# Eight-core attention and feed-forward kernel: five weight splits on GpSimd, one rounding step on ScalarE, and another order of steps

### Which function is being tuned?

```python
x = x + xattn0(layernorm(x), ctx)     # Q, K, V, O: 512x512 weights, 16 heads of 32
x = x + ffn0(layernorm(x))            # below
x = x + xattn1(layernorm(x), ctx, mask)
x = x + experts(layernorm(x))         # 8 experts, top 2, SwiGLU

def act_quant(x):
    scale = 127.0 / jnp.clip(jnp.max(jnp.abs(x), axis=-1, keepdims=True), 1e-05)
    return jnp.clip(jnp.round(x * scale), -128.0, 127.0) / scale
def bitlinear(x, w, b):               # w quantised to -1, 0, 1
    return act_quant(rmsnorm(x)) @ weight_quant(w).T + b
def ffn0(x):
    return bitlinear(gelu(bitlinear(x, w1, b1)), w2, b2)
```

### Which lines change?

The lo halves of O0, K1, V1, Q1 and O1 are made by GpSimd in two instructions, a multiplication by 16 in place in the raw buffer and a subtraction of the hi half. VectorE keeps K0, Q0 and V0. In the net, step Z's multiplication by gmul with the addition of the rounding constant goes from VectorE to ScalarE (Identity with scale and bias). The five listings of steps ahead of the experts, and the start of the experts', have another order; those of layer 0's attention, the net and layer 1's maxima are shown.

```diff
--- before.py
+++ after.py
@@ -85,50 +85,51 @@
...
 LAYER0_ATTENTION = """
-    S.0.0.0 means V.0.2.2 rows.0.3 w.O0 load.t1 V.0.3.1 S.0.0.1 tern.0 W.0.0.0 S.0.0.2 maskrow V.0.3.2 W.0.0.1
-    tern.1 S.0.0.3 load.t2 W.0.0.2 load.t3 V.0.3.0 S.0.1.0 load.t4 tern.2 W.0.0.3 S.0.1.1 W.0.1.0 S.0.1.2 load.t5
-    W.0.1.1 load.t6 tern.3 S.0.1.3 load.t7 tern.4 W.0.1.2 S.0.2.0 W.0.1.3 S.0.2.1 W.0.2.0 S.0.2.2 W.0.2.1 tern.5
-    S.0.2.3 mask W.0.2.2 S.0.3.0 tern.6 W.0.2.3 S.0.3.1 W.0.3.0 S.0.3.2 W.0.3.1 load.K1 S.0.3.3 W.0.3.2 tern.7
-    W.0.3.3
+    S.0.0.0 maskrow load.t0 w.O0 load.t1 load.t2 V.0.2.0 S.0.0.1 V.0.1.2 V.0.3.0 tern.0 W.0.0.0 V.0.3.1 S.0.0.2
+    V.0.2.2 rows.0.3 tern.1 S.0.0.3 W.0.0.1 load.t3 W.0.0.2 load.t4 S.0.1.0 tern.2 W.0.0.3 S.0.1.1 W.0.1.0
+    S.0.1.2 W.0.1.1 load.t5 tern.3 load.t6 load.K1 load.t7 S.0.1.3 W.0.1.2 S.0.2.0 tern.4 W.0.1.3 S.0.2.1 W.0.2.0
+    S.0.2.2 tern.5 W.0.2.1 S.0.2.3 W.0.2.2 mask S.0.3.0 load.V1 tern.6 W.0.2.3 S.0.3.1 W.0.3.0 S.0.3.2 W.0.3.1
+    S.0.3.3 W.0.3.2 W.0.3.3
 """
 
 LAYER0_NET = """
-    O.0.0 late.0 w.K1 O.0.2 O.0.1 s.norm2.0 O.0.3 s.norm2.1 n.norm2.0 K.1.0.0 C.0.0 load.V1 n.norm2.1 s.norm2.2
-    C.0.1 K.1.0.1 n.norm2.2 R.0.0 s.norm2.3 U.0.0 R.0.1 C.0.2 n.norm2.3 K.1.1.0 U.0.1 A.0.0 K.1.0.2 C.0.3 Z.0.0
-    R.0.2 K.1.1.1 b2 U.0.2 A.0.1 Z.0.1 R.0.3 K.1.1.2 G.0.0 A.0.2 U.0.3 K.1.2.1 Z.0.2 load.O1 G.0.1 s.norm1.0 w.V1
-    n.norm1.0 A.0.3 K.1.3.2 Z.0.3 load.Q1 K.1.3.0 s.norm1.1 G.0.2 K.1.2.2 s.norm1.2 n.norm1.1 n.norm1.2 G.0.3
-    s.norm1.3 w.Q1 K.1.3.1 n.norm1.3 K.1.2.0 bias.1
+    O.0.0 tern.7 O.0.2 O.0.3 O.0.1 w.K1 late.0 s.norm2.0 s.norm2.1 s.norm2.2 n.norm2.0 s.norm2.3 C.0.0 n.norm2.1
+    K.1.1.1 C.0.1 n.norm2.2 K.1.0.2 R.0.0 U.0.0 C.0.2 n.norm2.3 w.V1 K.1.0.1 R.0.1 U.0.1 A.0.0 load.O1 C.0.3
+    R.0.2 A.0.1 K.1.2.2 Z.0.0 K.1.1.0 U.0.2 b2 K.1.3.2 G.0.0 R.0.3 Z.0.1 K.1.3.0 U.0.3 A.0.2 G.0.1 Z.0.2 K.1.1.2
+    A.0.3 K.1.3.1 Z.0.3 s.norm1.0 K.1.0.0 G.0.2 s.norm1.1 n.norm1.0 load.Q1 s.norm1.2 n.norm1.1 n.norm1.2 G.0.3
+    s.norm1.3 n.norm1.3 w.Q1 K.1.2.0
 """
 
 LAYER1_MAXIMA = """
-    X.1.0 X.1.1 X.1.2 X.1.3 w.O1 V.1.1.0 Q.1.0 Q.1.3 V.1.0.0 M.1.0.0.0 M.1.0.2.0 M.1.0.0.1 Q.1.1 M.1.0.1.1
-    M.1.0.1.0 M.1.0.3.0 Q.1.2 M.1.0.2.1 V.1.1.1 M.1.0.3.1 M.1.1.2.1 rows.1.0 M.1.1.3.1 V.1.1.2 M.1.2.0.0 M.1.2.3.1
-    M.1.1.2.0 V.1.2.0 M.1.1.0.1 M.1.2.1.1 M.1.1.3.0 M.1.1.0.0 V.1.0.2 load.g0 M.1.2.3.0 M.1.1.1.0 M.1.1.1.1
-    rows.1.1 M.1.2.0.1 V.1.3.1 M.1.3.0.0 late.1 load.u0 M.1.3.3.1 M.1.2.1.0 V.1.0.1 M.1.3.2.1 M.1.3.0.1 M.1.3.2.0
-    V.1.3.0 M.1.2.2.0 M.1.2.2.1 M.1.3.3.0 V.1.3.2 M.1.3.1.1 M.1.3.1.0 V.1.2.2
+    X.1.0 bias.1 X.1.1 K.1.2.1 X.1.2 X.1.3 V.1.1.0 Q.1.0 Q.1.2 w.O1 Q.1.1 M.1.0.2.0 M.1.0.1.0 M.1.0.0.1 Q.1.3
+    load.g0 M.1.0.3.1 M.1.0.3.0 V.1.0.0 M.1.0.0.0 M.1.0.2.1 M.1.0.1.1 V.1.1.1 M.1.1.2.0 rows.1.0 M.1.2.0.1
+    M.1.1.0.1 V.1.3.1 M.1.1.3.1 M.1.1.2.1 load.u0 M.1.1.0.0 V.1.2.0 M.1.1.3.0 M.1.2.3.1 M.1.2.0.0 V.1.0.1
+    M.1.1.1.1 M.1.1.1.0 rows.1.1 M.1.2.1.0 V.1.1.2 M.1.2.2.1 M.1.3.2.1 M.1.3.0.0 late.1 V.1.0.2 M.1.2.2.0
+    M.1.3.3.0 M.1.3.1.1 V.1.2.2 M.1.3.1.0 M.1.3.2.0 M.1.3.0.1 V.1.3.0 M.1.2.3.0 load.d0 M.1.3.3.1 M.1.2.1.1
+    split.g0 split.u0 V.1.3.2
 """
...
@@ -151,6 +152,7 @@
 LOADS = [st[1] for st in STEPS if st[0] == "load" and st[1][0] != "x"]
 EXPERT_LOADS = [f"{k}{e}" for e in range(E) for k in "gud"]
 W_SLOT = {"K0": 0, "O0": 0, "Q1": 0, "V0": 1, "K1": 1, "O1": 1, "Q0": 2, "V1": 2}
+POOL_SPLITS = ("O0", "K1", "V1", "Q1", "O1")
 RING = []
 for st in STEPS:
     if st[0] in "OR" and st[1] == 0:
@@ -297,6 +299,7 @@
     XS = [st for st in STEPS if st[0] == "X"]
     x_done, xhi_made, xlo_made = count("x_done", XS), count("xhi_made", XS), count("xlo_made", XS)
     w_hi_made, w_lo_made = count("w_hi_made", W_NAMES), count("w_lo_made", W_NAMES)
+    w_scaled = count("w_scaled", [name for name in W_NAMES if name in POOL_SPLITS])
     ctxhi_made, ctx_made = count("ctxhi_made", range(NC)), count("ctx_made", range(NC))
     maxmm_done = count("maxmm_done", MAXIMA)
     max_made = count("max_made", MAXIMA)
@@ -895,6 +898,12 @@
                         act.wait_ge(gsum_made, t)
                     nc.scalar.activation(junk, g_act[:, t % 2, :], ACT.Square, accum_out=gsum[:, t:t + 1])\
                         .then_inc(gsum_made, 1)
+                elif st[0] == "Z":
+
+                    t = st[2]
+                    act.wait_ge(gmul_made, t + 1)
+                    nc.scalar.activation(g_act[:, t % 2, :], g_act[:, t % 2, :], ACT.Identity, bias=round_up[:, 0:1],
+                                         scale=gmul[:, t:t + 1]).then_inc(ground_made, 1)
                 elif st[0] == "split":
                     split_hi(st[1])
                 elif st[0] == "experts":
@@ -1104,10 +1113,6 @@
                 dve.wait_ge(gscale_made, 3 * t + 3)
                 nc.vector.scalar_tensor_tensor(gmul[:, col], grec[:, col], 127.0, grms[:, col], ALU.mult, ALU.mult)\
                     .then_inc(gmul_made, 1)
-                dve.wait_ge(gmul_made, t + 1)
-                dve.wait_ge(gsum_made, t + 1)
-                nc.vector.tensor_scalar(g_act[:, t % 2, :], g_act[:, t % 2, :], gmul[:, col], ROUND, ALU.mult, ALU.add)\
-                    .then_inc(ground_made, 1)
                 dve.wait_ge(ground_made, t + 1)
                 if t > 0:
                     after(dve, tr_done, f"G{t - 1}b")
@@ -1190,7 +1195,7 @@
                     normalise(*st[1:])
                     if st[1] == "norm2":
                         net_scales(st[2])
-                elif st[0] == "w":
+                elif st[0] == "w" and st[1] not in POOL_SPLITS:
                     name = st[1]
                     ws, cols = W_SLOT[name[:2]], weight_columns(name)
                     after(dve, w_hi_made, name)
@@ -1329,6 +1334,14 @@
                     net_bias()
                 elif st[0] == "A":
                     hidden_norm(st[2])
+                elif st[0] == "w" and st[1] in POOL_SPLITS:
+                    name = st[1]
+                    ws = W_SLOT[name]
+                    after(pool, w_hi_made, name)
+                    nc.gpsimd.tensor_scalar(slot(name), slot(name), WS, None, ALU.mult).then_inc(w_scaled.sem, 1)
+                    after(pool, w_scaled, name)
+                    nc.gpsimd.tensor_tensor(w_lo[:, ws, :, :], chunked(slot(name)), w_hi[:, ws, :, :], ALU.subtract)                        .then_inc(w_lo_made.sem, 1)
+                    after(pool, w_lo_made, name)
 
 
 def kernel(**inputs):
```

More of the change, by code:

```diff
@@ L87 @@
 LAYER0_MAXIMA = """
[L88 to L96, removed]
+    const load.c0 load.x0 s.norm0.0 ctx.0 w.K0 load.K0 s.norm0.1 w.K0first s.norm0.2 load.c1 s.norm0.3 load.Q0
+    n.norm0.0 load.c2 n.norm0.1 n.norm0.2 n.norm0.3 ctx.1 K.0.1.0 X.0.0 K.0.0.0 w.Q0 X.0.1 load.V0 load.a0
@@ new lines @@
+    K.0.0.1 X.0.2 X.0.3 ctx.2 Q.0.0 Q.0.1 K.0.0.2 M.0.0.1.1 M.0.0.1.0 w.V0 K.0.2.2 K.0.1.2 M.0.1.0.0 M.0.1.0.1
+    load.a3 V.0.1.1 abs.0 K.0.2.0 M.0.0.3.1 M.0.0.0.0 load.a1 M.0.0.0.1 K.0.3.0 M.0.0.3.0 K.0.1.1 abs.1 M.0.0.2.1
+    M.0.1.2.0 M.0.0.2.0 load.a2 Q.0.2 load.a5 Q.0.3 rows.0.0 M.0.1.2.1 M.0.1.1.0 bias.0 V.0.0.1 M.0.1.3.1 K.0.2.1
+    abs.2 M.0.2.2.1 M.0.2.3.0 K.0.3.2 load.a4 M.0.1.1.1 load.a6 M.0.2.2.0 M.0.2.0.1 K.0.3.1 V.0.2.1 M.0.1.3.0
+    M.0.2.3.1 M.0.2.1.0 V.0.0.0 abs.3 rows.0.1 M.0.2.1.1 M.0.3.0.0 M.0.3.3.0 load.a7 M.0.3.2.1 abs.4 load.x1
@@ L97 @@
+    abs.5 load.O0 V.0.3.2 M.0.2.0.0 M.0.3.1.1 rows.0.2 abs.6 M.0.3.3.1 M.0.3.0.1 abs.7 V.0.0.2 M.0.3.1.0
+    M.0.3.2.0 V.0.1.0 means
 """
 LAYER0_ATTENTION = """
-    S.0.0.0 means V.0.2.2 rows.0.3 w.O0 load.t1 V.0.3.1 S.0.0.1 tern.0 W.0.0.0 S.0.0.2 maskrow V.0.3.2 W.0.0.1
-    tern.1 S.0.0.3 load.t2 W.0.0.2 load.t3 V.0.3.0 S.0.1.0 load.t4 tern.2 W.0.0.3 S.0.1.1 W.0.1.0 S.0.1.2 load.t5
-    W.0.1.1 load.t6 tern.3 S.0.1.3 load.t7 tern.4 W.0.1.2 S.0.2.0 W.0.1.3 S.0.2.1 W.0.2.0 S.0.2.2 W.0.2.1 tern.5
@@ L121 @@
+    M.1.3.3.0 M.1.3.1.1 V.1.2.2 M.1.3.1.0 M.1.3.2.0 M.1.3.0.1 V.1.3.0 M.1.2.3.0 load.d0 M.1.3.3.1 M.1.2.1.1
+    split.g0 split.u0 V.1.3.2
 """
 LAYER1_ATTENTION = """
-    S.1.0.0 load.d0 V.1.2.1 S.1.0.1 W.1.0.0 rows.1.2 S.1.0.2 W.1.0.1 load.g1 S.1.0.3 W.1.0.2 S.1.1.0 W.1.0.3
-    S.1.1.1 split.u0 load.u1 W.1.1.0 S.1.1.2 W.1.1.1 S.1.1.3 W.1.1.2 split.g0 rows.1.3 S.1.2.0 load.u2 W.1.1.3
-    S.1.2.1 W.1.2.0 S.1.2.2 W.1.2.1 S.1.2.3 W.1.2.2 split.u1 S.1.3.0 W.1.2.3 S.1.3.1 load.g2 split.g1 W.1.3.0
@@ L127 @@
-    S.1.3.2 W.1.3.1 S.1.3.3 W.1.3.2 W.1.3.3
+    S.1.0.0 V.1.2.1 S.1.0.1 W.1.0.0 S.1.0.2 W.1.0.1 S.1.0.3 rows.1.2 W.1.0.2 S.1.1.0 W.1.0.3 S.1.1.1 W.1.1.0
+    rows.1.3 S.1.1.2 W.1.1.1 load.u1 S.1.1.3 W.1.1.2 S.1.2.0 W.1.1.3 S.1.2.1 W.1.2.0 S.1.2.2 W.1.2.1 S.1.2.3
+    split.u1 load.g1 W.1.2.2 S.1.3.0 load.g2 W.1.2.3 load.u2 S.1.3.1 W.1.3.0 split.g1 S.1.3.2 W.1.3.1 S.1.3.3
+    W.1.3.2 W.1.3.3
 """
 EXPERTS = """
-    O.1.0 s.normE.0 n.normE.0 O.1.1 O.1.3 O.1.2 experts
+    O.1.0 s.normE.0 O.1.1 O.1.3 n.normE.0 O.1.2 experts
```

### What did one profiled run look like?

How to read it: one execution, slowest core, us unless ns; L and a number is a source line. 1 busy time by engine, 2 the same in 40 slices (tenths; PEclk the granted TensorE clock), 3 DMA queues, 4 the chain that set the end, 5 groups by cost and what they waited for, 6 DMA issues and landing times.

```text
span 474.0 us, 8233 instructions; the slowest of 8 cores (455.2 to 474.0 us)
## 1 busy us (share of the span) xinstructions
PE 424.5 (90%) x3385; PEld 226.4 (48%) x3385; DVE 335.3 (71%) x453; ACT 217.0 (46%) x220; POOL 47.1 (10%) x82
## 2 busy tenths in 40 slices
PE   0767798989998997898998989999999989999997
PEld 0322343334554552344444434345555467777772
DVE  1832775886368768999997749992476778788733
ACT  3514316226879782156572621116789145244200
POOL 1513000020000000335131400000000000000000
PEclk9987899989999898999999999999999998888887
DMA  8998489994253535143248422332151699899400
GB/s 222 244 236 242 101 211 212 259 281 174 76 177 117 177 99 196 38 119 82 52 124 180 81 68 67 90 89 54 39 149 33 165 307 293 231 301 295 134 34 22
DMA packets 45495, 71.94 MB, mean 152 GB/s; under 512 B 4985, under 2 KB 17274, under 8 KB 45330
## 3 DMA queue, kind: packets, MB, share of 16 engines
q1 hardware_dynamic: 45458, 71.42, 54.8%
HBM read 57.48 MB, written 1.05 MB: 123 GB/s over the span
## 4 chain that ended last, share of the span: by engine, by line
PE 53%; DVE 21%; DMA 11%; issue 6%; ACT 5%; SPq 2%; POOL 2%; POOLq 0%; DVEq 0%; ACTq 0%
PE banks L525 9%; PE banks L527 9%; PE banks L526 9%; PE banks L765 7%; PE banks L616 5%; PE banks L643 5%; DMA k_stack<-stage 5%; PE banks L647 4%; DVE maxima L995 4%; PE banks L598 4%; DMA probs<-in_ctxT 3%; DVE probs L1085 2%; DMA raw<-in_w 2%; ACT probs L875 2%; DVE sum_sb L1030 2%
## 5 line engine op out<-in xcount | busy, mean ns | idle before, releaser
L995 DVE TENSOR_REDUCE maxima<-banks 128x2 f32<-128x1024 f32 x64 | 74.7, 1216 | 10.8 <-PE banks L598 10.8
L875 ACT ACTIVATE probs<-banks 128x1024 f32<-128x1024 f32 x64 | 61.9, 1024 | 10.5 <-PE banks L616 10.1
L841 ACT ACTIVATE stage<-banks,qkv_bias 128x512 f16<-128x512 f32 x32 | 21.8, 684 | 77.3 <-PE banks L527 42.8
L525 PE MATMUL banks<-ctx_hl,w_hi 128*128 128x512 f16 x96 | 38.4, 400 | 16.8 <-DVE w_lo L1197 12.5
L1213 DVE SCALAR_TENSOR_TENSOR stage<-banks,qkv_bias,stage 128x512 f16<-128x512 f32 x32 | 23.8, 747 | 30.2 <-ACT stage L841 30.2
L598 PE MATMUL banks<-k_stack,q_stack 97*128 97x512 f16 x128 | 33.4, 378 | 7.9 <-DVE maxima L995 4.2
L1030 DVE RECIPROCAL sum_sb<-banks 128x128 f32<-128x128 f32 (+1 forms) x14 | 27.7, 1981 | 17.4 <-PE banks L647 17.2
L616 PEld LDWEIGHTS banks<-q_stack,k_stack 99*128 99x128 f16 x384 | 25.7, 98 | 29.2 <-ACT probs L875 20.5
L849 ACT ACTIVATE v<-banks 128x512 f32<-128x512 f32 x24 | 14.3, 596 | 54.4 <-PE banks L527 54.2
L526 PE MATMUL banks<-ctx_hl,w_hi 128*128 128x512 f16 x96 | 38.4, 400 | 0.0
L527 PE MATMUL banks<-ctx_hl,w_lo 128*128 128x512 f16 x96 | 38.1, 397 | 0.0
(11 more groups left out here) (173 smaller groups left out, 843.0 us busy)
## 6 DMA issues: line engine op xcount, KB each, us to landing
raw<-in_gu SPq DMA_DIRECT2D x10, 1024.0 KB, 7.4
k_stack<-stage SPq DMA_DIRECT2D x72, 128.0 KB, 3.5
raw<-in_w SPq DMA_DIRECT2D x7, 1024.0 KB, 9.1
raw<-in_w1T SPq DMA_DIRECT2D x6, 1024.0 KB, 5.2
raw<-in_w2T SPq DMA_DIRECT2D x6, 1024.0 KB, 7.0
v<-in_gu SPq DMA_DIRECT2D x6, 1024.0 KB, 14.7
k_stack<-in_dw SPq DMA_DIRECT2D x5, 1024.0 KB, 8.4
q_stack<-stage SPq DMA_DIRECT2D x24, 128.0 KB, 3.3
```

Of the source, the lines that this page charges most:

```text
L525: nc.tensor.matmul(dst, lhs_hi(c), rhs_hi(c), start=(c == 0), stop=False)
L875: nc.scalar.activation(probs[:, i_st % 2, 2 * j:2 * j + 2, :], pairs[j][:, :, :], ACT.Exp, scale=float(DK) ** -0.5 / WS ** 2).then_inc(exp ...
L995: nc.vector.tensor_reduce(maxima[:, g % 2, 2 * j:2 * j + 2, t:t + 1].rearrange("p h o -> p (h o)"), pairs[MAX_PAIR[st]][:, :, :], AX, ALU. ...
```

### How fast was the old version?

| what | value |
|---|---|
| time, median of 3 | 467.47 us (463.86 to 467.84) |
| profiled execution, span of its slowest core (core 2) | 474.0 us |
| spans of the 8 cores | 455.2 to 474.0 us |
| busy, core 2: TensorE | 424.5 us (90%) |
| VectorE | 335.3 us (71%) |
| ScalarE | 217.0 us (46%) |
| GpSimd | 47.1 us (10%) |

### What did the forecast say?

The prediction took VectorE to bound layer 0's net and layer 1's maxima. It summed -9.7 (net) - 2.3 (O1's split) + 4 (ScalarE hand-over, TensorE) + 2 (late Q1) = -6 us, 467.5 to 461.5 us, range 455 to 469.

### Did it help?

The kernel now needs 7.2% more time.

The changed kernel takes 498.95 us (498.66 to 499.47, 4 runs) against 465.67 us for the kernel before on the same chip: a ratio of 1.0721, 95% interval 1.0671 to 1.077. It is 7% slower, 33 us, where 1.3% faster was forecast, and lies far outside the range.

A forecast was written before the change was run, and what follows sets the result against it.

The forecast's parts named there:

- VectorE sets the pace in the net: Layer 0's feed-forward net: VectorE is busy 18.98 of 20 us and carries almost the whole chain of waits, 181 to 249 us.
- the splits and roundings taken from it, 9.7 us, are mostly gained: Layer 0's net: K1's and V1's splits, 2.3 us each, and four roundings, 5.1 us in all, leave VectorE: -9.7 us.
- GpSimd's slowness matters only through Q1's lo half, 5 us late, for 2 us: Net's end: Q1's lo half comes about 5 us later; K and V projections cover most of it, leaving +2 us.
- the rounding on ScalarE costs back less than it saves: Layer 0's net: ScalarE's pass takes about 2.1 us instead of 1.29; with TensorE's own limit, 4 us are taken back.
- the order of steps can be left out of the sum: Steps ahead of the experts: the forecast's sum has no term for their new order.
- O1's split leaves 2.3 us in the maxima of layer 1: Layer 1's maxima, where VectorE is busy 28.29 of 30 us: O1's split leaves it, -2.3 us.
- the strongest way to a slower kernel: GpSimd's passes delay its short steps, Q1 is 5 us late, hand-overs eat the net's gain: 472 us; slower by over 1%: 0.11.

### Why was the prediction wrong?

**The main cause.** The kernel became 33 us (7%) slower, and the greater part of it is that five weight splits went to GpSimd: with only these put back on VectorE the kernel took 1.0224 of the time before instead of 1.0721, that is 23 us less (17 to 29 by the intervals). With only the splits moved, in the old order and with the rounding left on VectorE, it took 1.0642, 30 us more than before. The other 10 us are the rounding on ScalarE (about 6) and the new order of steps (about 4). A split that VectorE made in 2.3 us takes GpSimd 5.4 us for the multiplication by 16 and 4.1 to 5.6 us for the subtraction, and while these passes (GpSimd instructions over 2048 columns) run, many VectorE instructions stand still. In the changed kernel these were held, that is took far longer than usual beneath the new passes, ahead of TensorE; the numbers are core 7's, and the same five were held on all eight cores:

| VectorE instruction | normal | taken | beneath |
|---|---|---|---|
| bias onto 128 columns, ahead of the output projection | 0.29 us | 5.07 us | K1's multiplication |
| its low part, 128 columns | 0.35 us | 4.17 us | K1's subtraction |
| scale of the net's input, one column | 0.16 us | 3.03 us | V1's multiplication |
| rounding of the net's input, 512 columns | 0.47 us | 2.94 us | V1's subtraction |
| normalisation ahead of layer 1, 512 columns | 0.55 us | 5.70 us | Q1's multiplication |

The excesses add up to 4.8 + 3.8 + 2.9 + 2.5 + 5.1 = 19 us. Five more instructions of that core were held where less hung on them: two beneath O0's passes (4.06 us instead of 0.16, 5.09 instead of 1.22), and three beneath passes that GpSimd had before too but that the new order brought over them (4.27 instead of 0.94, 4.19 instead of 0.54, 3.26 instead of 0.16). All ten make 37 us. In the kernel before this core's VectorE was busy for 330.5 us, and 16.6 us of instructions had left it; it was busy for 350.8 us, 37 us more than the 313.9 that were left.

The mean over the cores of the stage from the first scores of layer 0 to the net's first transposition grew by 11.7 us when the splits went to GpSimd and all else stayed, and that of the net by 10.9 us. The 11.7 us are made of three parts. From the last matmul of the attention's weighted values to the last held instruction the time grew by 8.1 us: the two held instructions (8.6 us). The attention before that grew by 4.9 us, and there it is something else: O0's raw buffer is busy until GpSimd is through, and the next weights' load starts late. The chain of waits of the changed kernel there (start us, us, what):

```profile
119.28 1.92 ACT w_hi L821
121.28 5.38 POOL raw L1341
126.73 5.66 POOL w_lo L1343
132.41 6.28 DMA raw<-in_w1T
```

With the splits on VectorE that load began at 126 us, 6 us sooner. The stretch after the held instructions, the output projection and the norms, became 1.3 us shorter: TensorE no longer waits 3.2 us there for VectorE to make K1's lo half, but part of this is lost again by its clock. It had been busy for 1.56 of the 10 us before, and its granted clock then was 0.50, the lower of its two levels (1.2 of 2.4 GHz), for the next 6 us; its matmuls of 512 columns there started every 0.43 us, and every 0.22 us from 202 us on:

```profile
184.00:194.00 10.00, 1.56 (x8) 0.48 (x5) 9.89 (x4) 0.00 (x0) 9.14 (x2) 0.68 0.00 0
194.00:200.00 6.00, 4.55 (x11) 1.64 (x12) 5.72 (x11) 0.00 (x0) 0.00 (x0) 0.50 0.93 340
```

(The columns are stretch, length, busy us and instructions of TensorE, its weight loads, VectorE, ScalarE and GpSimd, granted clock, DMA share, GB/s.) The net's 10.9 us come near the other three rows of the table (10.5 us), but VectorE was also rid of V1's and Q1's splits there, 4.6 us, so the agreement is in part chance.

Not all of VectorE is held. Under the same passes it ran four additions that read one operand from PSUM in 2.71 us, their usual time; in the kernel before, a maximum over 2048 columns beneath GpSimd's addition of b2 took its usual 2.27 us; and a multiplication of one column beneath V1's multiplication took its usual 0.19 us. Held were multiplications and additions of more columns from SBUF to SBUF, and instructions with two SBUF inputs, of one column too.

The Trainium skill states this in "SBUF — State Buffer", section "Who interferes with whom": VectorE's second port pair is shared with GpSimd; a `tensor_scalar` or a copy can take it, in a mode that uses two ports, where its operands meet that mode's conditions, and an instruction with two SBUF inputs contends with a GpSimd instruction that reads SBUF. For the two-port mode it says: "Whoever issues first gets the shared pair for the whole instruction; the other **fully blocks** (not throttle)." By that rule, the trace agrees for the two instructions ahead of the output projection, 5.07 and 4.17 us, each to the end of the pass. Two rows of the table fit it less well. The normalisation of 5.70 us started 0.05 us ahead of Q1's multiplication and was held even so, until the next pass had begun; so small a difference can't say which engine asked first. And the scale of the net's input, one column, was let go 1.7 us before V1's multiplication ended, after the same 3.03 us on all eight cores; there the measurement decides. VectorE's row and GpSimd's, of each of the two:

```profile
216.76 3.03 DVE L1072 SCALAR_TENSOR_TENSOR zmul<-zrec,rms 128x1 f32<-128x1 f32 x1
216.14 5.37 POOL L1341 TENSOR_SCALAR raw<-raw 128x2048 f32<-128x2048 f32 x1
...
292.09 5.70 DVE L960 TENSOR_SCALAR q_stack<-xres,meanvar,rstd 128x512 f32<-128x512 f32 x1 [0.93 <-POOL rstd L1259]
292.14 5.37 POOL L1341 TENSOR_SCALAR raw<-raw 128x2048 f32<-128x2048 f32 x1
```

**Each step of the prediction.**

- *That VectorE sets the pace in the net, and that the splits and roundings taken from it, 9.7 us, are mostly gained.* The reading of the pace was right for the kernel before; the gain did not come. VectorE's busy time on core 7 rose from 330.5 to 350.8 us, although 16.6 us of instructions had left it. This is the step that failed: it took GpSimd's time as free and put at nothing what the passes do to VectorE while they run, which was up to 5.1 us for each held instruction and 37 us in all.
- *That GpSimd's slowness matters only through Q1's lo half, 5 us late, for 2 us.* Lateness was the wrong price. On no core of the changed kernel did TensorE wait for a lo half of GpSimd, Q1's among them. And with VectorE making all lo halves and GpSimd only repeating its two passes behind it, the kernel still took 1.0705 of the time before. The passes were mis-sized as well: 3 us were assumed for the multiplication, 5.4 were measured.
- *That the rounding on ScalarE costs back less than it saves (4 us given back for it and for TensorE, against 5.1 saved).* It cost more than it saved: with the splits on VectorE, moving it took the kernel from 1.0091 to 1.0224 of the time before. VectorE's 1.29 us became a wait of 2.16 us for ScalarE in each tile, since nothing stood between in the list; that is 0.9 us times four, of about 6 us (the two intervals leave 0.2 to 2.5%). The rest isn't settled.
- *That the order of steps can be left out of the sum.* Alone it cost 0.9%. It brings the attention forward by 4 to 7 us and lengthens the net by 9.4 us. Two things are seen in the net, without their shares being separated: GpSimd's addition of b2 now falls on VectorE's scale step (3.26 us instead of 0.16, once), and TensorE, with more gaps, is granted 0.83 (220 to 240 us) and 0.87 (260 to 280 us) where it had 1.00. Its 64 matmuls of the down projection go from a mean of 379 ns to 487 ns:

```profile
L717 PE MATMUL banks<-w,v 128*128 128x512 fp8e4 x64 | 14.5, 379 | 3.6 <-ACT v L888 3.6
```

```profile
L720 PE MATMUL banks<-w,v 128*128 128x512 fp8e4 x64 | 20.3, 487 | 6.4 <-ACT v L891 6.4
```

  (the first row is the kernel before, the second the new order alone.)
- *That O1's split leaves 2.3 us in the maxima of layer 1.* That stretch did get 2 us shorter, from 53.6 to 51.8 us, but by the order: it was as short with O1's split still on VectorE.
- *That the strongest way to a slower kernel is long passes in front of GpSimd's short variance and scale steps, 472 us.* The direction was right, but not the mechanism: 472 us is some 5 us of loss where 33 us were measured, and in the changed kernel VectorE waited only 1.6 us for these steps (2.8 us in the kernel before). Where other runs let that happen it was dear: 8.1 us at once when GpSimd began K1's passes only after VectorE's split, and 6.7 us (on three cores 4.1 us more) when GpSimd was given passes that nobody reads, in the old order.

**What the trace of the kernel before had shown.** The same collision was on the chain of waits of its slowest core, core 2, with a pass that GpSimd already had (and on core 1, 4.45 us, but on none of the other six). VectorE's row and GpSimd's:

```profile
93.95 4.35 DVE L1006 TENSOR_SCALAR m_parts<-maxima 128x16 f16<-128x16 f32 x1
...
93.74 4.52 POOL L1326 TENSOR_TENSOR xres<-xres,bo_rows 128x2048 f32<-128x2048 f32 x1 [50.46 <-DMA xres<-in_x]
```

Sixteen columns in 4.35 us, where the other seven of the kind take 0.17: it was the one row to read before giving an engine's neighbour 47 us of work.

### What carries over to other kernels?

An idle GpSimd is not free capacity for a kernel that VectorE bounds: before moving a pass there, look for VectorE instructions that take far longer than their group's median and see whether a GpSimd pass lies over them; each long pass can cost about its own length on VectorE's chain. Count a moved pass three times: what it holds, what stands behind it on its new engine, and when its buffer comes free for the next load. And work handed to another engine only saves time if the first has something else in its list until it comes back.

### What did the runs show of the hardware that was not expected?

- GpSimd multiplies 2048 float32 columns by a constant in 5.37 us, longer than it adds two such arrays (4.5 us) or subtracts into float16 (4.06 us); VectorE's comparable passes took 1.23 to 1.29 us.
- It works both ways: VectorE's split of 2.26 us held a one-column addition of GpSimd for 2.14 us instead of 0.19, in the kernel before. In the changed kernel O0's subtraction took 5.65 us instead of 4.1; a VectorE instruction of 1.75 us with two SBUF inputs had started just ahead of it.
- Not every pass holds to its end. Beneath a GpSimd multiplication of 5.37 us a one-column VectorE instruction with two inputs was let go after 3.03 us, 1.7 us before the end. Beneath GpSimd multiplications that read the same 128 columns eight times and write float16, in pieces of 1024 columns, VectorE's normalisation took 1.36 us and not the piece's 2.8 us. Why is open.
